# A drain with its output projection in another PSUM bank, and GpSimd's sends, bias additions and fold in another order

### What does this kernel compute?

```python
# x, ctx: (128, 64, 128); 16 heads of 8; 8 experts, 128 -> 256 -> 128
x = x + tanh(g_xattn) * attention(layernorm(x), ctx, ctx)   # softmax(q k^T / sqrt(8)) v, then W_o, biases
h = layernorm(x)
gates = softmax((h @ w_red) @ normalized(wg).T)             # 8 experts
e, score = argmax(gates), max(gates)                         # one expert a token
x = x + tanh(g_ffn) * score * (gelu(h @ W1[e] + b1[e]) @ W2[e] + b2[e])
```

### What was edited?

In slots from 66 (`APART`) on, the projection goes to the bank `m1`, the value products signal by themselves, and the residual comes behind VectorE's second transpose. Before, step 18 sends units 52 to 59, all ahead of scatter 0, and units 60 to 63 go ahead of scatter 6; after, step 18 sends units 52 to 55, units 56 to 59 go ahead of scatter 3 and units 60 to 63 ahead of scatter 9. The gate norm of the last chunk moves from ahead of scatter 0 to ahead of scatter 1. The bias additions alternate with the norm's pieces from chunk 2 on, and the fold of the first-layer weights is done in four parts in steps 5 to 8 in place of two in steps 6 and 7.

```diff
+APART = NU + 2
...
+        def attn_out(k):
+            return m1[:, 0:DX] if k >= APART else pv[:, 2 * P:2 * P + DX]
...
-                 17: (4, 4), 18: (1, 7)}
+                 17: (4, 4), 18: (0, 4)}
+        late_sends = {3: (56, 60), 9: (60, 64)}
...
             def norm(c):
...
                 for u in range(CU):
                     i = nc.gpsimd.tensor_scalar(xn[:, u, :], XC[c % 3][:, u, :], nmean[:, u:u + 1], rstd[:, u:u + 1],
                                                 ALU.add, ALU.mult)
-                i.then_inc(xn_ok, 1)
-                with_bias(c)
+                    if u == CU - 1:
+                        i.then_inc(xn_ok, 1)
+                    i = nc.gpsimd.tensor_tensor(X[:, CU * c + u, :], XC[c % 3][:, u, :], tgbo[:, :], ALU.add)
+                i.then_inc(xb_ok, 1)
...
-                r = slice(NE // 2 * half, NE // 2 * half + NE // 2)
+                r = slice(2 * pair, 2 * pair + 2)
...
-            for s in range(NC + 4):
+            for s in range(NC + 3):
...
-                if 6 <= s < 8:
-                    fold_bias(s - 6)
+                if 5 <= s < 9:
+                    fold_bias(s - 5)
...
             for i in range(NT):
                 q = i % NB
-                if i == 6:
-                    send(*GROUPS[LAST])
+                if i == 1:
+                    gate_norm(NC - 1)
+                if i in late_sends:
+                    send(*late_sends[i])
                 pool.wait_ge(f_out, i + 1)
...
+            def residual(k):
+                n = k - LAGO
+                if 0 <= n < NU:
+                    dve.wait_ge(pv_ps, pv_turn(k))
+                    dve.wait_ge(xb_ok, n // CU + 1)
+                    dve.wait_ge(lgx_ok, n // CU + 1)
+                    nc.vector.scalar_tensor_tensor(out=XR[:, n, 0:DX], in0=attn_out(k), scalar=tg[:, 0:1], in1=XR[:, n, 0:DX],
+                                                   op0=ALU.mult, op1=ALU.add).then_inc(x1_ok, 1)
...
-                    dve.wait_ge(pv_ps, pv_turn(k))
+                    if k < APART:
+                        dve.wait_ge(pv_ps, pv_turn(k))
+                    else:
+                        dve.wait_ge(val_ps, k - APART + 1)
                     nc.vector.transpose(TV[:, :, :].rearrange("p a r -> p (a r)"), pv[:, 0:2 * P]).then_inc(tv_ok, 1)
...
+                if k < APART:
+                    residual(k)
...
                     nc.vector.transpose(OT[n % 2][:, :], NV[:, :, :, :].rearrange("p a l d -> p (a l d)")).then_inc(ot_ok, 1)
+                if k >= APART:
+                    residual(k)
...
-                if no >= 1:
-                    pe.wait_ge(x1_ok, min(no, NU))
+                if 1 <= no and k <= APART:
+                    pe.wait_ge(x1_ok, no)
...
+                if k >= APART and last is not None:
+                    last.then_inc(val_ps, 1)
+                if k == APART:
+                    pe.wait_ge(v_ok, NC)
+                if k > APART:
+                    pe.wait_ge(x1_ok, no)
                 if 0 <= no < NU:
                     pe.wait_ge(ot_ok, no + 1)
-                    last = nc.tensor.matmul(pv[:, 2 * P:2 * P + DX], OT[no % 2][:, :], wox[:, :], start=True, stop=True,
+                    last = nc.tensor.matmul(attn_out(k), OT[no % 2][:, :], wox[:, :], start=True, stop=True,
...
+                if k == 1:
+                    pe.wait_ge(x1_ok, NU)
```

More of the change, by code:

```diff
@@ L193, in gated_block @@
         s1_ps, mxa_ok, mx_ok, mT_ps, mS_ok, s2_ps, pt_ok = (sem(n) for n in ("s1_ps", "mxa_ok", "mx_ok", "mT_ps", "mS_ok", "s2_ps", "pt_ok"))
-        pv_ps, tv_ok, rec_ok, nv_ok, ot_ok, x1_ok = (
-            sem(n) for n in ("pv_ps", "tv_ok", "rec_ok", "nv_ok", "ot_ok", "x1_ok"))
+        pv_ps, val_ps, tv_ok, rec_ok, nv_ok, ot_ok, x1_ok = (
+            sem(n) for n in ("pv_ps", "val_ps", "tv_ok", "rec_ok", "nv_ok", "ot_ok", "x1_ok"))
         gsq_ok, gve_ok, g_pay, xw_ps, xwT_ok, xwt_ps, lgx_ok = (
@@ L279, in weights @@
                 if s == 9:
-                    sp.wait_ge(w1_ok, 2)
+                    sp.wait_ge(w1_ok, 4)
                     sp.dma_start(w1[D - 1:D, :, :], b1.rearrange("(o e) h -> o e h", o=1)).then_inc(bs_in, 16)
@@ L366, in with_bias @@
             def with_bias(c):
[L367 to L370, removed]
+                pool.wait_ge(std_ok, 2)
+                nc.gpsimd.tensor_scalar(XR[:, CU * c:CU * c + CU, R_MEAN], XR[:, CU * c:CU * c + CU, R_MEAN], bmean[:, 1:2], None,
+                                        ALU.add)
                 for u in range(CU):
@@ L391, in gate_norm, with fold_bias @@
                 nc.gpsimd.tensor_tensor(XR[:, CU * c:CU * c + CU, R_RSTD], gve[:, :], mhalf[:, :], ALU.pow).then_inc(g_pay, 1)
-            def fold_bias(half):
+            def fold_bias(pair):
                 pool.wait_ge(w1_in, 16 * 2 * NE)
-                r = slice(NE // 2 * half, NE // 2 * half + NE // 2)
+                r = slice(2 * pair, 2 * pair + 2)
                 nc.gpsimd.tensor_tensor(w1[:, r, :], w1[:, r, :], w1l[:, r, :], ALU.subtract).then_inc(w1_ok, 1)
```

### What did one profiled run look like?

How to read it: one execution, slowest core, us unless ns; L and a number is a source line. 1 busy time by engine, 2 the same in 40 slices (tenths; PEclk the granted TensorE clock), 3 DMA queues, 4 the chain that set the end, 5 groups by cost and what they waited for, 6 DMA issues and landing times.

```text
span 359.0 us, 15452 instructions
## 1 busy us (share of the span) xinstructions
PE 313.3 (87%) x5630; PEld 237.2 (66%) x5630; DVE 287.3 (80%) x1031; ACT 241.0 (67%) x604; POOL 255.6 (71%) x411
## 2 busy tenths in 40 slices
PE   2969999999999999999998976686977999999970
PEld 1536766775775776676776654465865998999960
DVE  7786989889999999989998999876787666666630
ACT  3566799898889898989979965545433555555520
POOL 6493754366596898889789677777667777777771
PEclk9987999999999999999999999967999999999996
DMA  5354435334413523323211121161134443333110
GB/s 117 92 153 153 101 107 142 99 100 104 121 63 92 160 68 123 107 76 99 93 43 64 58 74 52 60 159 63 51 89 130 135 113 108 112 102 102 60 41 0
DMA packets 47157, 34.01 MB, mean 95 GB/s; under 512 B 9800, under 2 KB 42955, under 8 KB 47083
## 3 DMA queue, kind: packets, MB, share of 16 engines
q1 hardware_dynamic: 42440, 23.90, 24.0%
q0 software_dynamic: 4352, 9.00, 7.5%
q10 hardware_dynamic: 292, 0.13, 0.1%
HBM read 17.13 MB, written 10.04 MB: 76 GB/s over the span
## 4 chain that ended last, share of the span: by engine, by line
PE 57%; DVE 21%; issue 8%; ACT 5%; POOL 3%; SPq 2%; DMA 2%; POOLq 0%; DVEq 0%; ACTq 0%
PE m L1349 11%; PE sc L1257 9%; PE pv L1209 5%; PE sc L1134 5%; DVE mx L989 5%; PE pv L1215 4%; PE m L1311 4%; PE sc L1144 3%; PE m L1304 3%; PE sc L1127 3%; DVE TV L995 2%; PE sc L1249 2%; PE m L1346 2%; PE m L1227 2%; ACT PT L601 2%
## 5 line engine op out<-in xcount | busy, mean ns | idle before, releaser
L989 DVE TENSOR_REDUCE mx<-sc 128x8 f32<-128x512 f32 x128 | 82.1, 683 | 14.3 <-PE sc L1144 13.5
L476 POOL DMA_INDIRECT out<-fo,rr x71 | 69.6, 980 | 22.6 <-issue 21.4
L405 POOL DMA_INDIRECT records<-XR,pos x64 | 63.2, 988 | 20.1 <-issue 16.5
L601 ACT ACTIVATE PT<-sc 128x512 f32<-128x512 f32 x64 | 38.1, 595 | 22.9 <-issue 14.8
L1349 PE MATMUL m<-w,fgT 128*128 x284 | 50.6, 301 | 0.1
L1257 PE MATMUL sc<-fxT,w1s 128*128 128x128 f32 x284 | 45.8, 285 | 4.6 <-DVE w1s L977 4.1
L1209 PE MATMUL pv<-PT,V 128*32 128x64 f32 x2048 | 43.0, 225 | 6.5 <-DVE NV L1011 5.7
L1060 DVE SCALAR_TENSOR_TENSOR fo<-m,rr 128x128 f32<-128x128 f32 x71 | 24.8, 350 | 29.1 <-PE m L1349 29.1
L1257 PEld LDWEIGHTS sc<-fxT,w1s 128*128 128x128 f32 x284 | 38.6, 197 | 6.7 <-ACT fxT L583 4.5
L583 ACT ACTIVATE fxT<-sc 128x128 f32<-128x128 f32 x71 | 19.7, 277 | 34.6 <-PE sc L1249 34.3
L1209 PEld LDWEIGHTS pv<-PT,V 128*32 128x32 f32 x2048 | 32.5, 111 | 14.9 <-DVE XR L1001 5.8
(11 more groups left out here) (209 smaller groups left out, 717.0 us busy)
## 6 DMA issues: line engine op xcount, KB each, us to landing
rr<-records SPq DMA_DIRECT2D x71, 72.0 KB, 1.9
XC<-in_x SPq DMA_DIRECT2D x16, 256.0 KB, 4.3
C<-in_ctx SPq DMA_DIRECT2D x16, 256.0 KB, 3.7
Qd<-Qf SPq DMA_DIRECT2D x64, 64.0 KB, 1.9
Kd<-kb SPq DMA_DIRECT2D x64, 32.0 KB, 2.3
w<-in_L_ffn_W SPq DMA_DIRECT2D x16, 128.0 KB, 3.0
out<-fo,rr POOLq DMA_INDIRECT x71, 2.3
w1l<-in_L_ffn_W SPq DMA_DIRECT2D x8, 128.0 KB, 3.7
```

Source lines behind the costliest of these rows:

```text
L405: nc.gpsimd.indirect_dma_start(out=records, out_offset=bass.IndirectOffsetOnAxis(ap=pos[:, u:u + 1], axis=0), in_=XR[:, u, :], in_offset=N ...
L476: nc.gpsimd.indirect_dma_start(out=out_rows, out_offset=bass.IndirectOffsetOnAxis(ap=rr[q][:, R_ID:R_ID + 1].bitcast(U32), axis=0), in_=fo ...
L601: nc.scalar.activation(pt[:, 0:2], sc[:, 0:2, 256:512], ACT.Exp)
L989: nc.vector.tensor_reduce(mx[c % 2][:, t:t + 2, HI * u:HI * u + HI], sc[:, t:t + 2, 0:256].rearrange("p t (i k) -> p t i k", i=HI), AX_X, ...
```

### What were the times without the change?

| | us |
|---|---|
| median of three runs | 361.03 (359.53 to 362.67) |
| the profiled execution | 361.99, its span 359.0 |
| busy: PE, DVE, ACT, POOL | 313.3, 287.3, 241.0, 255.6 |
| 217 to 246 us: DVE transposes waiting for the projection | 2.3 in two waits |
| 225 to 245 us: DVE busy | 15.93 of 20 |
| 225 to 260 us: granted clock of TensorE | 0.88, 0.78, 0.77 of full speed |
| 280 to 340 us: PE busy | 59.7 of 60 |
| 340 to 350 us: PE busy, then to the end | 7.41 of 10, then 0 |
| one GpSimd scatter, from start to start | 1.28 |

### What was predicted before the run?

VectorE was taken to bound the drain, GpSimd all from the first scatter on. A start 2 to 3 us earlier against a list net 3.0 us longer gave about nothing: 360.8 us, range 358.0 to 363.5 us.

### What happened to the run time?

Slower: a run takes 1.2% more time than it did.

| | before | after |
|---|---|---|
| median of ten runs, us | 362.99 | 367.38 |
| ratio, 95% interval | | 1.0121 (1.0069 to 1.0172) |
| span of the profiled execution, us | 359.0 | 364.8 |
| multiplication of the masked maxima in step 9 starts at, us | 123.11 | 124.34 |
| first tile's result on VectorE, us | 251.44 | 253.22 |

What follows compares the result with a forecast made beforehand.

Steps and rivals of the forecast that it cites:

- GpSimd's list as the bound behind the first scatter: From first scatter to the end GpSimd goes from one scatter to the next; its list grows by net 3.0 us.
- 6.4 us of added work: GpSimd behind the first scatter: four more send records, 5.1 us, and one gate norm, 1.3 us.
- 3.4 us that come back: GpSimd's list: the 2.27 us wait, some 0.6 us of an early one, and 0.5 us at the first scatter return.
- the 0.5 us at the first scatter: GpSimd's first scatter was to follow its tile's result at once, giving back 0.5 us.
- the wait of 2.27 us: GpSimd's one long wait behind the first scatter, taken to be given back in whole against the added work.
- a drain 2 to 3 us shorter: VectorE's drain: the first tile's result, at 251.44 us before, was to come some 2 to 3 us earlier.
- VectorE's two waits for the output projection: In two drain slots VectorE's transpose waits 1.00 and 1.28 us; both were to be freed, 2.3 us.
- The residual addition as a piece of its own: VectorE's drain: the residual, no longer filling the transpose gap, costs 0.08 us more in each of nine slots, 0.7 us.
- A faster clock for the first tiles: A shorter drain may keep TensorE's clock up for the first tiles, 0.5 to 1 us gained.
- the fold in four parts as a neutral move: The fold in four parts keeps GpSimd's work as it is where TensorE is full; no cost claimed.
- The alternated bias additions: They keep GpSimd's work as it is, in a stretch where TensorE is full; no cost claimed.
- The strongest way to a faster kernel: Nine drain slots each about 0.7 us shorter, start 6 us earlier: 358 us, or 357 us with a faster clock.

### Why was the prediction wrong?

**The main cause.** The forecast was a time level with the kernel before, as a shorter drain would pay for a longer list of GpSimd; measured were 367.38 us, 1.2% more than the 362.99 us of before. The change takes four sends out of the time in which GpSimd waits for the first tile and puts them between the scatters, together with a gate norm. GpSimd then stood still for 7.45 us ahead of the first scatter, while the rows of these four units were ready, and from the first to the last scatter it took 101.70 us in place of 97.71 us. That is the larger part: the moved sends and gate norm alone, in the kernel before, cost 0.94% (0.48 to 1.39), where the whole change cost 1.21%. With the four sends put back ahead of the first scatter the whole change took 364.08 us, 0.3% more than before with an interval that holds 1 (0.9984 to 1.0078). With the fold of the first-layer weights in two parts again too it took 361.07 us, 0.7% less than the kernel before in the same rounds; why it is less stays open.

**GpSimd's list as the bound behind the first scatter: right, its size somewhat low.** The prediction saw that GpSimd goes from scatter to scatter to the end, and put the longer list at 3.0 us: 6.4 us of added work less 3.4 us that come back. From the first result to the last scatter the trace shows 102.86 us in place of 98.88 us, 3.98 us more. Not given back were the 0.5 us at the first scatter, which starts 1.16 us behind its result where it was 1.17 us, and 0.3 us of the wait of 2.27 us that GpSimd had ahead of its last sends, since the normal pause stays; with them the sum is 3.8 us. That the list is the bound shows at the end: the last tile's result comes 1.93 us later than before, its scatter 5.76 us later. The Trainium skill (Perfetto Trace Analysis, section "Tensor Engine Instruction (MATMUL, LD_WEIGHTS)") says that GpSimd, unlike TensorE, keeps strictly to the order of its instructions. The trace agrees: the ready sends waited 7.45 us behind a scatter that was not.

**The step that failed: a drain 2 to 3 us shorter, to pay for that list.** It paid nothing. From the transpose of slot 66, the first of the drain, to the first tile's result it took 31.87 us before and 32.41 us after, and 32.79 us with the drain's order changed alone. The 0.54 us by themselves show no loss either: with the sends and the fold put back the new drain took 31.96 us, and the old one took 32.15 us with the fold alone changed. Three terms of the gain were mis-sized.

- VectorE's two waits for the output projection, 2.3 us, were taken to vanish. They fell by 0.96 us, to 0.43 and 0.89 us: the transpose now waits for the value products. TensorE's timeline after the change:

```profile
233.69 1.08 PE L1227 MATMUL pv<-PT,V 128*32 128x64 f32 x32 [1.00 <-DVE NV L1027]
...
236.64 1.08 PE L1227 MATMUL pv<-PT,V 128*32 128x64 f32 x32
```

The first time the value products had themselves waited for VectorE's division of the slot before, the second time they came right behind the scores. Both times they took 1.08 us, at a granted clock of 0.80 (225 to 235 us) and 0.86 (235 to 245 us), where in step 9 of the same trace they take 0.65 us (at 126.10 us), at a clock of 1.00.

- The residual addition as a piece of its own was put at 0.08 us a slot. Before, it filled the pause behind the transpose, and its place there was nearly free. VectorE's timeline of slot 66, before and then after:

```profile
219.57 0.44 DVE L995 STREAM_TRANSPOSE TV<-pv 128x256 f32<-128x256 f32 x1
219.93 0.32 DVE L1001 SCALAR_TENSOR_TENSOR XR<-pv,tg,XR 128x137 f32<-128x137 f32 x1
220.17 0.24 DVE L1006 RECIPROCAL pv<-TV 128x16 f32<-128x16 f32 x1
...
221.01 0.18 DVE L858 TENSOR_TENSOR ky<-ky,oh 128x64 f32<-128x64 f32 x1
```

```profile
220.81 0.44 DVE L1016 STREAM_TRANSPOSE TV<-pv 128x256 f32<-128x256 f32 x1
221.28 0.26 DVE L1022 RECIPROCAL pv<-TV 128x16 f32<-128x16 f32 x1
...
222.14 0.32 DVE L995 SCALAR_TENSOR_TENSOR XR<-m,tg,XR 128x137 f32<-128x137 f32 x1
222.38 0.21 DVE L867 TENSOR_TENSOR ky<-ky,oh 128x64 f32<-128x64 f32 x1
```

From the transpose to the next piece of routing it is 1.44 us before and 1.57 us after. That is 0.13 us here and 1.1 us over the nine slots, more than the waits gave.

- A faster clock for the first tiles was put at 0.5 to 1 us. No run shows this term: the granted clock from 245 to 260 us was 0.77 before and after.

**A second step that failed: the fold in four parts as a neutral move.** The fold of the first-layer weights in four parts in place of two was put at nothing, as GpSimd's work stays the same in a stretch where TensorE is full. The sum stays, its place doesn't. The fourth part, 1.27 us, falls into step 8 of GpSimd's loop, in which four sends already fill GpSimd, ahead of the multiplication of step 9, which TensorE's scores need. TensorE's wait there grew from 0.38 to 1.64 us, and with the fold alone changed the multiplication starts at 124.39 us, as with the whole change (124.34 us), where it was 123.11 us. From the multiplication of step 8 to that of step 9 it takes 15.39 to 15.43 us in the three kernels with four parts and 14.14 to 14.15 us in the four with two. After the change step 9 on TensorE and slot 66 on VectorE are both 1.24 us later.

**The alternated bias additions: right, no cost in the steps ahead of the drain.** Without them the fold alone brings step 9 to the same place within 0.05 us, and in the kernel that keeps them and has the fold in two parts it takes 14.15 us from step 8 to step 9, as before.

The sum as the traces have it is 1.24 + 0.54 + 3.98 = 5.76 us at the last scatter. The strongest way to a faster kernel that was named, nine shorter drain slots and a start 6 us earlier, fell with the drain.

### What carries over to other kernels?

On an engine that works its list in order and has no slack to the end, a piece put behind the first late item costs its length less the waits that it fills (6.4 us of pieces cost 3.98 us here), and a pause ahead of that item is the place for it: look when the piece's data is ready, and put it there. A wait in the trace is worth only what the next thing in line allows; ask what the engine would wait for next, and what filled its pauses. Cutting an off-path piece in parts moves it into other steps, and one step that is already full is enough to pass the delay on, here by 1.24 us.

### What was not expected of the hardware?

With the drain alone changed, first and last scatter start 99.87 us apart, though nothing of GpSimd's list had changed (97.71 us before). There GpSimd's pause between two scatters is often longer than 0.30 us, and once it waits 1.47 us for a tile. The timeline of VectorE and GpSimd in that kernel:

```profile
280.26 0.33 DVE L982 COPY w1s<-w 128x256 f32 x1
280.89 0.97 POOL L481 DMA_INDIRECT out<-fo,rr  x1 [0.47 <-issue]
...
283.01 0.32 DVE L982 COPY w1s<-w 128x256 f32 x1
283.63 0.97 POOL L481 DMA_INDIRECT out<-fo,rr  x1 [0.49 <-issue]
```

Both scatters start 0.30 us behind the end of VectorE's weight copy (280.59 and 283.33 us), as if the copy held them. From 280 to 340 us these copies take 382 ns each there and 314 ns in the kernel before, where the pauses in that stretch are 0.30 us. The Trainium skill (SBUF — State Buffer, section "SBUF: two separate sides") says that a VectorE copy in fp32 from SBUF to SBUF locks GpSimd out of a port that it needs to write its DMA descriptors, whichever comes first holding it for the whole instruction. The starts of these two scatters agree; the hold for a whole instruction doesn't show in them, as each copy begins 0.14 to 0.16 us before the record of the scatter ahead of it ends. No run here moved the copy to test it.
